# A graph layer's sender gather: twelve of 216 columns off GpSimd instead of eight, by other engines

## The chip, the cores and the metric

The kernel runs on one core of one Trainium2 chip. The metric is the device time of one execution in microseconds (us). Before the change it is 5406.63 us, the median of three runs (5404.42 to 5407.09). The engines are named as in the profile: PE is TensorE, DVE VectorE, ACT ScalarE, POOL GpSimd, SP SyncE (which here only issues DMAs).

## The reference

A graph of 12,500 nodes with 64 features and 412,500 edges, sorted by receiver (`dst`), goes through two layers, each with a layer norm and relu ahead of it and a residual around it. The first is a gated MLP over the edge features, summed by receiver. The second is attention over the edges:

```
s_proj = x @ Ws + bs ; r_proj = x @ Wr + br        # 4 heads of 16
se = s_proj[senders] ; re = r_proj[receivers]      # senders = src
logits = einsum('ehd,d->eh', mish(se + re), aw) + ab
alpha  = softmax of logits over the edges of one receiver
out    = segment_sum(alpha[..., None] * se, receivers)
```

What matters here is `s_proj[senders]`: 412,500 rows of 64 floats, each from a node that nothing orders.

## The kernel before, in words

The program has an edge stage (the MLP), a node stage (`update_nodes`, which makes `s_proj` in device memory and a transposed copy of it on chip, `sT`, 64 partitions by 12,544 nodes), the attention loop, and a last stage that merges states across partitions.

In the attention each of 128 partitions owns a run of 3,224 consecutive edges. A chunk takes 24 edges of each partition (the last two take 16); there are 135 chunks, with buffers in threes (`B = 3`). Column k of a chunk is one edge per partition, 128 edges. Its sender rows are a 128 x 64 tile, and there are three ways to bring it:

- GpSimd issues one indirect DMA per column (L1101), with the node numbers from the tile `idx`. This is the rule.
- "Picks" (`PATTERN`): the rows of one column are fetched one by one, 128 DMAs of 256 bytes, into the tile `fetched`. SyncE issues five of the eight groups of 16 rows (L1059) and ScalarE three (L1216). Before each group the 16 addresses are read from the on-chip tile `picks` into registers by one register load. ScalarE later copies the column into its place (L1255).
- "Copies" (`COPIED`): VectorE copies the column's nodes from `sT` into the tile `turned`, one 64 x 1 column per node (L1296), in groups of 16 with a register load each; TensorE transposes it (L1161) and ScalarE places it (L1260).

The order is written out by hand. Nine chunks make a round (`ROUND = 3` bodies of three chunks), and rounds are repeated 14 times in a hardware loop of each engine; three chunks stand ahead of it and six behind it. `PATTERN` and `COPIED` say which of the nine chunks lose a column to picks and copies: 6 and 2 of the 216. The groups of a round are spread evenly over its nine chunks by `part`; `LEAD` and `COPY_LEAD` say how many columns are worked ahead of the round.

Per chunk, VectorE multiplies (mish, L1352), copies its lot of nodes, computes the receiver part (L1308 to L1319), adds the senders (L1333, which gives z), and then runs the softmax's scans. ScalarE issues the next chunk's index copy (idx, L1186), its lot of row DMAs, tanh of z (L1192), the two exponentials (L1237, L1238), a spread of the decay (L1241), the other steps of mish (L1198, L1200), some placements, and the states (L1263, L1264), for which it waits for VectorE's end of the chunk. TensorE spreads the next chunk's keep flags (L1133), computes the logits (L1142) and turns a copied column. SyncE loads receivers (L1038, behind VectorE's L1312), stores states (L1043) and fetches its lot. GpSimd's gather of chunk c + 3 waits for `se_used` of chunk c, behind L1375.

The index tiles `picks` and `copied` are loaded by SyncE in the node stage, one DMA of single words per column (L777), ahead of the writes of the `s_proj` table (L784).

Of the kernel before, what the change touches and what calls it, by code (L numbers as in the profile page):

```python
# [23 lines left out]
F = 64  # L24
# [40 lines left out]
ACT_ROWS = [(ahead, j, g) for ahead, j in COMING for g in range(SHARE, P // GANG)]  # L65
SP_FIRST = [(0, j, g) for j in range(LEAD) for g in range(SHARE)]
ACT_FIRST = [(0, j, g) for j in range(LEAD) for g in range(SHARE, P // GANG)]
COPIED = [(0, 2), (2, 2)]
NCOPY = len(COPIED)
COPY_LEAD = 1  # L70
COPIES = SB * NCOPY + COPY_LEAD
COPY_ROWS = [(ahead, j, g) for ahead, j in [divmod(COPY_LEAD + k, NCOPY) for k in range(NCOPY)] for g in range(P // GANG)]
COPY_FIRST = [(0, j, g) for j in range(COPY_LEAD) for g in range(P // GANG)]
# [25 lines left out]
class Body:  # L99
# [14 lines left out]
    def picks(self, b):  # L114

        if isinstance(self.s, int) and (self.s < 0 or self.chunk(b) == CA - 1):
            return False
        return (self.u, b) in PATTERN
# [4 lines left out]
    def copies(self, b):  # L123

        if isinstance(self.s, int) and (self.s < 0 or self.chunk(b) >= CA - 2):
            return False
        return (self.u, b) in COPIED

    def copy(self, b):
        return self.s * NCOPY + COPIED.index((self.u, b))  # L130

    def others(self, b):

        return self.picks(b) + self.copies(b)

    def landed(self, b):

        if isinstance(self.s, int) and self.s < 0:
            return 16 * TA
        every = sum(at[1] == b for at in PATTERN + COPIED)  # L140
        here = sum(at[1] == b and at[0] <= self.u for at in PATTERN + COPIED)
        if isinstance(self.s, int) and self.chunk(b) >= CA - 2:
            here += TA - TL - ((self.u, b) in PATTERN) - ((self.u, b) in COPIED)
        return self.s * (16 * (TA * ROUND - every)) + 16 * (TA * (self.u + 2) - here)
# [12 lines left out]
def copied_column(j):  # L157

    return TA - 1 - (COPIED[j] in PATTERN)


def copied_edges(m):

    s, j = divmod(m, NCOPY)
    u, b = COPIED[j]
    return Body(s, u).chunk(b) * TA + copied_column(j)

# [536 lines left out]
def update_nodes(nc, R, A, D, gathered0):  # L704


    with ExitStack() as ctx:
# [54 lines left out]
        edges = [(R["picks"], [column_of(m) for m in range(PICKS)]), (R["copied"], [copied_edges(m) for m in range(COPIES)])]  # L762

        @block.sync
        def _(sp):
# [7 lines left out]
            for tile, first in edges:  # L773
                for m, at in enumerate(first):
                    column = A["src"][at::RUN]
                    even = column.shape[0] // GANG
                    sp.dma_start(tile[0:even, m, :], column[0:even * GANG].rearrange("(g q) -> g q", q=GANG), allow_slow_non_contiguous=True)\  # L777
                        .then_inc(picks_in, 16)
                    if column.shape[0] < P:
                        sp.dma_start(tile[even:even + 1, m, 0:GANG - 1], column[even * GANG:P - 1].rearrange("(g q) -> g q", g=1),  # L780
                                     allow_slow_non_contiguous=True).then_inc(picks_in, 16)
# [4 lines left out]
            sp.wait_ge(picks_in, 16 * sum(1 + (at + (P - 1) * RUN >= E) for _, first in edges for at in first))  # L786
# [147 lines left out]
def attention(nc, R, A, D, gathered0, state_rows, states_in):  # L934

    with ExitStack() as ctx:
# [56 lines left out]
        copied = sem("copied")  # L993
# [8 lines left out]
        act_turn = sem("act_turn")  # L1002
# [116 lines left out]
        def _(pe):  # L1119
# [17 lines left out]
            def logits(c):  # L1137

                w = width(c)
                by_dim = narrow(mish, w).rearrange("p (h d) t -> p d h t", h=H)  # L1140
                for d in range(HD):
                    last = nc.tensor.matmul(lg_ps(w), scaled[:, d, :], by_dim[:, d, :, :], start=d == 0, stop=d == HD - 1)  # L1142
                last.then_inc(lg_ready, 1)

            def body(at, last=False):
                for b in range(B):
                    c = at.chunk(b)
                    pe.wait_ge(mish_ready, c + 1)
                    if not isinstance(c, int):
                        pe.sem_inc(pe_turn, 1)  # L1150
                    if not (last and b + 1 >= B):
                        spread_keep(c + 1)
                    logits(c)
                    ahead, b2 = at.after(b + 2)
                    if not (last and b + 2 >= B) and ahead.copies(b2):
                        m, j = ahead.copy(b2), COPIED.index((ahead.u, b2))
                        pe.wait_ge(copied, m + 1)
                        pe.sem_inc(pe_turn, 1)
                        pe.wait_ge(copy_placed, m + 1)
                        pe.sem_inc(pe_turn, 1)  # L1160
                        nc.tensor.transpose(turn_bank[:, 0:F], turned[j][:, :], R["ident"][0:F, 0:F]).then_inc(copy_turned, 1)  # L1161
# [13 lines left out]
        def _(act):  # L1175
# [26 lines left out]
            def registers(name):  # L1202
                return [act.alloc_register(f"{name}_{q}") for q in range(GANG)]

            def fetch(s, pieces):

                for ahead, j, g in pieces:
                    m = (s + ahead) * NPICK + j
                    if g == SHARE and not (isinstance(m, int) and m < NPICK):
                        act.wait_ge(placed, m + 1)  # L1210
                        act.sem_inc(act_turn, 1)
                    rows_at = registers(f"own{'' if isinstance(s, int) else 's'}{ahead}_{j}_{g}")
                    act.reg_load(rows_at, R["picks"][g:g + 1, bass.ds(m, 1), :].rearrange("a i q -> a (i q)"))
                    for q in range(GANG):
                        at = act.snap(rows_at[q], donate=True, min_val=0, max_val=(NN - 1) * 4 * F)
                        act.dma_start(fetched[j][g * GANG + q:g * GANG + q + 1, :].bitcast(u8), s_bytes[:, bass.ds(at, 4 * F)]).then_inc(fetched_in[j], 16)  # L1216

            def body(at, last=False):
                if at is FIRST:
                    lots = [part(ACT_FIRST, b, B) for b in range(B)]  # L1220
                elif isinstance(at.s, int) and at.s == SB:
                    lots = [[] for b in range(B)]
                else:
                    lots = [part(ACT_ROWS, at.u * B + b, ROUND * B) for b in range(B)]
                ahead_s = 0 if at is FIRST else at.s
                for b in range(B):
# [6 lines left out]
                    fetch(ahead_s, lots[b])  # L1233
# [22 lines left out]
                    if not (last and b + 2 >= B) and ahead.copies(b2):  # L1256
                        j = COPIED.index((ahead.u, b2))
                        wait(act, se_used, c)
                        act.wait_ge(copy_turned, ahead.copy(b2) + NCOPY + 1)
                        nc.scalar.activation(se[b2][:, copied_column(j), :], turn_bank[:, 0:F], ACT.Copy).then_inc(copy_placed, 1)  # L1260
# [20 lines left out]
        def _(dve):  # L1281
# [3 lines left out]
            def copy(s, pieces):  # L1285

                for ahead, j, g in pieces:
# [4 lines left out]
                    nodes = [dve.alloc_register(f"copy{'' if isinstance(s, int) else 's'}{ahead}_{j}_{g}_{q}") for q in range(GANG)]  # L1292
                    dve.reg_load(nodes, R["copied"][g:g + 1, bass.ds(m, 1), :].rearrange("a i q -> a (i q)"))
                    for q in range(GANG):
                        at = dve.snap(nodes[q], donate=True, min_val=0, max_val=NN - 1)
                        last = nc.vector.tensor_copy(turned[j][:, g * GANG + q:g * GANG + q + 1], R["sT"][:, bass.ds(at, 1)])  # L1296
                    if g == P // GANG - 1:
                        last.then_inc(copied, 1)

            def receivers(at, b, more=True):  # L1300
# [4 lines left out]
                hold, new = rneg(w), narrow(rnew, w)  # L1305
# [15 lines left out]
            def add_senders(at, b, more=True):  # L1321
# [7 lines left out]
                if at.copies(b):  # L1329
                    dve.wait_ge(copy_placed, at.copy(b) + 2)  # L1330
# [4 lines left out]
            def body(at, last=False):  # L1335
                if at is FIRST:
                    copy_lots = [part(COPY_FIRST, b, B) for b in range(B)]
                elif isinstance(at.s, int) and at.s == SB:
                    copy_lots = [[] for b in range(B)]
                else:  # L1340
                    copy_lots = [part(COPY_ROWS, at.u * B + b, ROUND * B) for b in range(B)]
                for b in range(B):
# [4 lines left out]
                    sums, dens = narrow(wse, w).rearrange("p (h d) t -> p h d t", h=H), narrow(dse, w)  # L1347
# [4 lines left out]
                    nc.vector.tensor_tensor(narrow(mish, w), rneg(w), narrow(t1, w), ALU.mult).then_inc(mish_ready, 1)  # L1352
# [32 lines left out]
                    do(nc.vector.tensor_tensor_scan(work_ps[:, 0:F * w], work_ps[:, 0:F * w], flat(narrow(wse, w)), 0.0, ALU.mult, ALU.add))  # L1385
# [184 lines left out]
def gnn_program(nc, A, out):  # L1570
# [8 lines left out]
    with ExitStack() as ctx:  # L1579
# [11 lines left out]
        for name, shape, dt in [("sT", [F, NN], f32), ("copied", [P // GANG, COPIES, GANG], i32), ("bias", [F, 1], f32)]:  # L1591
# [32 lines left out]
```

## Time and profile before

| | |
|---|---|
| median of three runs | 5406.63 us |
| profiled execution, own time | 5402.85 us |
| its span | 5401.0 us |
| GpSimd gathers of the loop's line L1101 | 3100 (2024 into `se`, 1012 into `r_se`, 64 ahead of the loop) |
| VectorE busy, share | 4344.4 us, 80% |
| GpSimd busy, share | 3544.2 us, 66% |
| ScalarE busy, share | 2573.8 us, 48% |

The edge stage fills the first 1090 us or so, the attention runs from about 1345 to 5265 us. Register, branch, semaphore and DMA-issuing instructions are not counted as busy. A GpSimd gather's duration is the time GpSimd takes to issue it, not that of its transfer. "Issue" as the reason of an idle spell means that the engine waited for nothing that the profile shows.

### The profile page before, as it was taken

To read this page: it belongs to the slowest core of one execution; us is meant where nothing else is said; L and a number is where in the kernel's file an instruction comes from. 1 tells how busy PE (TensorE), PEld (TensorE's weight loads), DVE (VectorE), ACT (ScalarE), POOL (GpSimd) and SP (SyncE) were. 2 spreads that over 40 slices of the span, in tenths; PEclk is the share of its full clock that TensorE was granted. 3 is DMA by queue.
4 is the path that set the end of the run, shared out by engine and by line. 5 is a ranking of instruction groups with operands and counts; after the bars stand their busy time and mean duration, and the time that the engine had idled before them with its cause. 6 is when DMAs were issued, how large, how long until landed. Compare 5 with 4: busy or idle time off the path is not lost. (4 is left out here: it accounts for less than half of the span.)

```text
span 5401.0 us, 87509 instructions
## 1 busy us (share of the span) xinstructions
PE 2074.6 (38%) x13723; PEld 1324.3 (25%) x13723; DVE 4344.4 (80%) x7930; ACT 2573.8 (48%) x3381; POOL 3544.2 (66%) x3640
## 2 busy tenths in 40 slices
PE   8999999935122222122222222222222222222220
PEld 3444444423122122122122122122122112122220
DVE  6999998863688888888888888888888888888872
ACT  7999999912334434433433433433433433433440
POOL 2444430067777777777777777777777777777756
PEclk9999999955555555556565555556556565556555
DMA  8888888731333333333333333333333333333322
GB/s 216 266 260 265 263 262 268 251 56 43 82 90 78 90 90 77 90 90 78 90 90 78 89 90 78 90 90 81 86 90 79 88 90 77 90 90 89 78 69 51
DMA packets 334408, 630.20 MB, mean 117 GB/s; under 512 B 135533, under 2 KB 139142, under 8 KB 333712
## 3 DMA queue, kind: packets, MB, share of 16 engines
q1 hardware_dynamic: 208608, 501.64, 28.8%
q0 software_dynamic: 116528, 123.71, 12.8%
q14 instruction: 428, 3.51, 0.2%
q10 hardware_dynamic: 8832, 1.15, 0.1%
q8 instruction: 12, 0.20, 0.0%
HBM read 391.04 MB, written 235.04 MB: 116 GB/s over the span
## 5 line engine op out<-in xcount | busy, mean ns | idle before, releaser
L1101 POOL DMA_INDIRECT se<-s_proj,idx x2024 | 1912.1, 945 | 617.5 <-issue 612.4
L1133 PE MATMUL held_ps<-r_keep,ident 128*128 (+2 forms) x935 | 205.0, 361 | 3007.3 <-DVE mish L1352 2981.2
L1192 ACT ACTIVATE t<-held_ps 128x1536 f32<-128x1536 f32 x135 | 194.9, 1444 | 2180.3 <-DVE held_ps L1333 2180.3
L1101 POOL DMA_INDIRECT r_se<-s_proj,idx x1012 | 955.3, 944 | 308.7 <-issue 301.1
L1133 PEld LDWEIGHTS held_ps<-r_keep,ident 128*128 128x128 bf16 x935 | 68.4, 119 | 3098.3 <-issue 2921.5
L1142 PEld LDWEIGHTS heads_bank<-mish,scaled 128*128 128x128 f32 x4320 | 742.9, 267 | 22.4 <-DVE mish L1352 10.7
L1142 PE MATMUL heads_bank<-mish,scaled 128*128 128x96 f32 (+1 forms) x4320 | 726.5, 349 | 10.5 <-DVE mish L1352 10.5
L1296 DVE COPY turned<-r_sT 64x1 f32 x3712 | 434.2, 146 | 323.8 <-issue 323.8
L523 DVE TENSOR_TENSOR_SCAN sums<-keepb,sums,msg 128x1024 f32<-128x1024 bf16 x201 | 472.6, 2351 | 32.1 <-DVE msg L514 27.3
L458 ACT ACTIVATE hidden<-h_ps,r_b1g 128x1024 f32<-128x1024 f32 x404 | 459.3, 1137 | 7.0 <-PE h_ps L402 6.9
L1315 DVE TENSOR_TENSOR_SCAN held_ps<-held_ps,rnew 128x1536 f32<-128x1536 f32 x135 | 452.2, 3350 | 4.6
L1385 DVE TENSOR_TENSOR_SCAN work_ps<-work_ps,wse 128x1536 f32<-128x1536 f32 x135 | 452.2, 3350 | 4.6
L413 PE MATMUL v_ps<-hidden,r_w2g 64*64 64x512 f32 x1616 | 440.3, 612 | 15.9 <-issue 1.9
L414 PE MATMUL g_ps<-hidden,r_w2g 64*64 64x512 f32 x1616 | 440.1, 618 | 0.0
L402 PE MATMUL h_ps<-edges,r_w1g 64*64 64x512 f32 x3232 | 433.9, 595 | 13.9 <-DMA r_w1g<-in_L_gnn_G 7.8
L663 POOL DMA_INDIRECT nodes<-in_dst,block x102 | 167.2, 1639 | 366.5 <-DVE block L554 335.3
L1308 DVE SCALAR_TENSOR_TENSOR rnew<-held_ps,rs 128x1536 f32<-128x1536 f32 x135 | 370.9, 2748 | 25.7 <-DMA rs<-sums 12.8
L465 ACT ACTIVATE value<-v_ps,b 128x512 f32<-128x512 f32 x404 | 281.3, 696 | 73.1 <-PE v_ps L413 67.5
L514 DVE SCALAR_TENSOR_TENSOR msg<-gate,value 128x1024 f32<-128x1024 f32 x202 | 246.5, 1220 | 74.2 <-ACT gate L468 70.8
L1352 DVE TENSOR_TENSOR mish<-held_ps,t 128x1536 f32<-128x1536 f32 x135 | 236.2, 1750 | 78.6 <-issue 43.2
L424 PEld LDWEIGHTS tr_ps<-r_ident,sums 128*128 128x128 f32 x1616 | 211.0, 194 | 339.8 <-issue 199.7
L424 PE MATMUL tr_ps<-r_ident,sums 128*128 128x128 f32 x1616 | 288.0, 301 | 13.0 <-DVE sums L523 7.8
(224 smaller groups left out, 4624.4 us busy)
## 6 DMA issues: line engine op xcount, KB each, us to landing
states<-arows SPq DMA_DIRECT2D x133, 864.0 KB
fetched<-s_proj SPq DMA_DIRECT2D x6960, 0.2 KB
edges<-in_edge_attr SPq DMA_DIRECT2D x202, 512.0 KB, 5.0
sums<-rows SPq DMA_DIRECT2D x402, 256.0 KB
rs<-sums SPq DMA_DIRECT2D x133, 768.0 KB, 5.3
fetched<-s_proj ACTq DMA_DIRECT2D x4176, 0.2 KB
keepb<-keep SPq DMA_DIRECT2D x404, 128.0 KB, 3.9
se<-s_proj,idx POOLq DMA_INDIRECT x2024
```

The lines of the kernel that those rows point to most:

```text
L402: last = nc.tensor.matmul(h_ps[u][units, s, :], R["w1g1"][feats, units], edges[m][feats, half], start=True, stop=True)
L413: last_v = nc.tensor.matmul(v_ps[out, :], R["w2g2"][0:F, :], hid[0:F, s, :], start=True, stop=True)
L414: last_g = nc.tensor.matmul(g_ps[out, :], R["w2g2"][F:2 * F, :], hid[F:2 * F, s, :], start=True, stop=True)
L424: last = nc.tensor.transpose(tr_ps[:, k, j * P:(j + 1) * P], cols[:, 4 * k + j, :], R["ident"][:, :])
L458: nc.scalar.activation(hidden[u][:, :, :], h_ps[u][:, :, :], ACT.Silu, bias=R["b1g1"][:, :]).then_inc(hidden_ready, 1)
L523: nc.vector.tensor_tensor_scan(sums[m][:, :], keepb[m][:, :], msg[m % 2][:, :], carry, ALU.mult, ALU.add).then_inc(scanned, 1)
L1101: pool.indirect_dma_start(out=se[b][:, k, :], out_offset=None, in_=D["s_proj"], in_offset=bass.IndirectOffsetOnAxis(ap=node[:, k:k + 1], a ...
L1142: last = nc.tensor.matmul(lg_ps(w), scaled[:, d, :], by_dim[:, d, :, :], start=d == 0, stop=d == HD - 1)
L1296: last = nc.vector.tensor_copy(turned[j][:, g * GANG + q:g * GANG + q + 1], R["sT"][:, bass.ds(at, 1)])
L1308: nc.vector.scalar_tensor_tensor(new, hold, 1.0, rs[b][:, 0:w, :].rearrange("p k f -> p f k"), ALU.subtract, ALU.mult).then_inc(rnew_ready, 1)
L1315: nc.vector.tensor_tensor_scan(held_ps[:, 0:F * w], held_ps[:, 0:F * w], flat(new), 0.0, ALU.mult, ALU.add)\
L1385: do(nc.vector.tensor_tensor_scan(work_ps[:, 0:F * w], work_ps[:, 0:F * w], flat(narrow(wse, w)), 0.0, ALU.mult, ALU.add))
```

## The change

It takes twelve of the 216 sender columns of a round off GpSimd, where the kernel before takes eight. Picks go from six to four and are fetched by SyncE alone, all eight groups; ScalarE issues no row DMA any more. Copies go from two to eight: six by ScalarE, as one-column activations in the place where its row DMAs were, and two by VectorE. Copies come in groups of 32 nodes with one register load of 32 instead of groups of 16. To make room on chip the tile `mish` is replaced by `t1` (written in place), and `rnew` and `wse` become one tile `products`. Four more gathers are left out per round, and two more in the six chunks behind the loop.

```diff
-PATTERN = [(0, 0), (0, 2), (1, 0), (1, 2), (2, 0), (2, 2)]
+PATTERN = [(0, 0), (1, 0), (1, 2), (2, 1)]
-LEAD = 3
-SHARE = 5
+LEAD = 2
+SHARE = P // GANG
-ACT_ROWS = [(ahead, j, g) for ahead, j in COMING for g in range(SHARE, P // GANG)]
-COPIED = [(0, 2), (2, 2)]
+CGANG = 32
+COPIED = [(0, 0, "act"), (0, 1, "dve"), (0, 2, "act"), (1, 0, "act"), (1, 1, "act"), (1, 2, "act"), (2, 0, "dve"), (2, 2, "act")]
-COPY_LEAD = 1
+COPY_LEAD = 4
...
+def own_copies(eng):
+    mine = [j for j in range(NCOPY) if COPIED[j][2] == eng]
+    lead, n = sum(j < COPY_LEAD for j in mine), len(mine)
+    first = [(0, j, g) for j in mine[:lead] for g in range(P // CGANG)]
+    rows = [(ahead, mine[k], g) for ahead, k in [divmod(lead + k, n) for k in range(n)] for g in range(P // CGANG)]
+    return first, rows
...
-        rnew = sb("rnew", [P, F, TA])
+        products = sb("products", [P, F, TA])
-        mish = sb("mish", [P, F, TA])
-        wse = sb("wse", [P, F, TA])
...
             # tensor, behind the logits of a chunk
+                        for j in ahead.copies(b2):
+                            pe.wait_ge(copied[COPIED[j][2]], copies_done(ahead.s, j))
+                            pe.wait_ge(copy_placed, ahead.s * NCOPY + j + 1)
+                            nc.tensor.transpose(turn_bank[:, 0:F], turned[j][:, :], R["ident"][0:F, 0:F]).then_inc(copy_turned, 1)
...
             # scalar
                 act.wait_ge(z_ready, c + 1)
+                wait(act, lg_ready, c)
                 nc.scalar.activation(narrow(t1, w), rneg(w), ACT.Tanh, scale=0.5).then_inc(mish_steps, 1)
-            def fetch(s, pieces):
+            def copy(s, pieces):
                 for ahead, j, g in pieces:
+                    m = (s + ahead) * NCOPY + j
+                    if g == 0:
+                        act.wait_ge(copy_turned, m + 1)
+                    nodes = [act.alloc_register(...) for q in range(CGANG)]
+                    act.reg_load(nodes, R["copied"][g:g + 1, bass.ds(m, 1), :].rearrange("a i q -> a (i q)"))
+                    for q in range(CGANG):
+                        at = act.snap(nodes[q], donate=True, min_val=0, max_val=NN - 1)
+                        last = nc.scalar.activation(turned[j][:, g * CGANG + q:g * CGANG + q + 1], R["sT"][:, bass.ds(at, 1)], ACT.Copy)
+                    if g == P // CGANG - 1:
+                        last.then_inc(copied["act"], 1)
...
             # vector
-                    nc.vector.tensor_tensor(narrow(mish, w), rneg(w), narrow(t1, w), ALU.mult).then_inc(mish_ready, 1)
+                    nc.vector.tensor_tensor(narrow(t1, w), rneg(w), narrow(t1, w), ALU.mult).then_inc(mish_ready, 1)
```

VectorE's copy differs only in the group's size. The index tile `copied` grows from 29 to 116 columns and `picks` shrinks from 87 to 58; both are loaded as before.

## Rows read from the trace of the kernel before

**Rows 1.** The page, part 1: busy us, share of the span, instructions of each engine.

```profile
PE 2074.6 (38%) x13723; PEld 1324.3 (25%) x13723; DVE 4344.4 (80%) x7930; ACT 2573.8 (48%) x3381; POOL 3544.2 (66%) x3640
```

**Rows 2.** Waits, all engines, 1500 to 5000 us: us, times, longest.

```profile
ACT t L1192 <- DVE held_ps L1333: 1965.0, 122, 17.8
POOL se L1101 <- issue: 566.3, 1856, 0.3
...
DVE dse L1374 <- ACT heads_bank L1237: 46.1, 122, 0.4
```

**Rows 3.** Timeline of GpSimd, 2994 to 3255 us: start, duration, gather [idle before].

```profile
2994.06 0.95 POOL L1101 DMA_INDIRECT r_se<-s_proj,idx  x1 [0.30 <-issue]
...
3253.95 0.94 POOL L1101 DMA_INDIRECT r_se<-s_proj,idx  x1 [0.30 <-issue]
```

**Rows 4.** Timeline of VectorE (one row TensorE's), the loop's turn.

```profile
3015.15 1.76 DVE L1352 TENSOR_TENSOR mish<-held_ps,t 128x1536 f32<-128x1536 f32 x1 [0.24 <-DVE nlast L1386]
...
3018.27 1.86 DVE L1296 COPY turned<-r_sT 64x1 f32 x16 [1.36 <-issue]
3018.52 4.91 PE L1142 MATMUL heads_bank<-mish,scaled 128*128 128x96 f32 x32
...
3021.34 1.86 DVE L1296 COPY turned<-r_sT 64x1 f32 x16 [1.20 <-issue]
...
3047.18 1.76 DVE L1352 TENSOR_TENSOR mish<-held_ps,t 128x1536 f32<-128x1536 f32 x1 [3.28 <-issue]
...
3307.08 1.76 DVE L1352 TENSOR_TENSOR mish<-held_ps,t 128x1536 f32<-128x1536 f32 x1 [3.27 <-issue]
```

**Rows 5.** Timeline of VectorE behind its only load of one register.

```profile
1152.25 0.28 DVE L924 SCALAR_TENSOR_TENSOR r_base<-half_ps,r_mhot,r_base 128x64 f32 x1 [1.11 <-issue]
```

**Rows 6.** Timeline of ScalarE and its DMA queue, one chunk.

```profile
3014.39 0.27 ACT L1180 ACTIVATE knegf<-r_keep 128x96 f32 x1
3014.56 0.24 ACT L1255 ACTIVATE r_se<-fetched 128x64 f32<-128x64 f32 x1
...
3016.59 0.45 ACTq L1216 DMA_DIRECT2D fetched<-s_proj  x1
3016.60 0.21 ACT L1186 ACTIVATE idx<-r_src 128x24 int32 x1
...
3033.25 1.45 ACT L1192 ACTIVATE t<-held_ps 128x1536 f32<-128x1536 f32 x1 [16.44 <-DVE held_ps L1333]
3035.60 0.26 ACT L1237 ACTIVATE heads_bank<-exin 128x96 f32<-128x96 f32 x1 [0.90 <-DVEq L1372]
```

**Rows 7.** Waits of SyncE's DMA queue, 1500 to 5000 us.

```profile
SPq L1038 <- DVE rnew L1312: 301.0, 82, 5.8
```

**Rows 8.** Timeline of SyncE's DMA queue, turns with four and with three pieces.

```profile
2910.32 0.37 SPq L1038 DMA_DIRECT2D rs<-sums  x1
...
2915.09 24.98 SPq L1059 DMA_DIRECT2D fetched<-s_proj  x64
2940.38 0.36 SPq L1038 DMA_DIRECT2D rs<-sums  x1
...
2945.65 18.45 SPq L1059 DMA_DIRECT2D fetched<-s_proj  x48
```

**Rows 9.** Timeline ahead of the loop: SyncE's loads, VectorE's projections, GpSimd's last scatter.

```profile
1096.85 62.12 SPq L777 DMA_DIRECT2D r_picks<-in_src  x84
...
1164.82 20.02 SPq L777 DMA_DIRECT2D r_copied<-in_src  x28
...
1187.39 1.88 SPq L784 DMA_DIRECT2D s_proj<-sr  x3
...
1227.53 1.28 DVE L896 TENSOR_TENSOR sr<-pr_ps,r_bsr 128x512 f32<-128x512 f32 x2 [26.93 <-DMA sums<-sr,r_start]
...
1319.69 1.28 DVE L896 TENSOR_TENSOR sr<-pr_ps,r_bsr 128x512 f32<-128x512 f32 x2 [6.30 <-PE pr_ps L821]
...
1341.88 0.97 POOL L799 DMA_INDIRECT sums<-sr,r_start  x1 [0.30 <-issue]
```

More of the change, by code:

```diff
@@ L125, in copies @@
         if isinstance(self.s, int) and (self.s < 0 or self.chunk(b) >= CA - 2):
[L126 to L130, printed above, removed]
+            return []
+        return [j for j, at in enumerate(COPIED) if at[:2] == (self.u, b)]
     def others(self, b):
-        return self.picks(b) + self.copies(b)
+        return self.picks(b) + len(self.copies(b))
     def landed(self, b):
@@ L142, in landed @@
         if isinstance(self.s, int) and self.chunk(b) >= CA - 2:
-            here += TA - TL - ((self.u, b) in PATTERN) - ((self.u, b) in COPIED)
+            here += TA - TL - sum(at[:2] == (self.u, b) for at in PATTERN + COPIED)
         return self.s * (16 * (TA * ROUND - every)) + 16 * (TA * (self.u + 2) - here)
@@ L785, in _ @@
             sp.wait_ge(src_in, 48)
-            sp.wait_ge(picks_in, 16 * sum(1 + (at + (P - 1) * RUN >= E) for _, first in edges for at in first))
+            sp.wait_ge(picks_in, 16 * sum(1 + (at + (P - 1) * RUN >= E) for _, _, first in edges for at in first))
             for b in range(SR):
@@ L992, in attention @@
         placed = sem("placed")
-        copied = sem("copied")
+        copied = {name: sem(f"copied_{name}") for name in sorted({at[2] for at in COPIED})}
         copy_turn = sem("copy_turn")
@@ L1154, in body @@
                     ahead, b2 = at.after(b + 2)
[L1155 to L1161, printed above, removed]
+                    if not (last and b + 2 >= B):
+                        for j in ahead.copies(b2):
+                            pe.wait_ge(copied[COPIED[j][2]], copies_done(ahead.s, j))
+                            pe.sem_inc(pe_turn, 1)
+                            pe.wait_ge(copy_placed, ahead.s * NCOPY + j + 1)
+                            pe.sem_inc(pe_turn, 1)
+                            nc.tensor.transpose(turn_bank[:, 0:F], turned[j][:, :], R["ident"][0:F, 0:F]).then_inc(copy_turned, 1)
             pe.sem_inc(copy_turned, NCOPY)
@@ L1200, in soften @@
                 nc.scalar.activation(t, t, ACT.Tanh, scale=-1.0).then_inc(mish_steps, 1)
-            def registers(name):
-                return [act.alloc_register(f"{name}_{q}") for q in range(GANG)]
-            def fetch(s, pieces):
+            def copy(s, pieces):
                 for ahead, j, g in pieces:
[L1208 to L1216, printed above, removed]
+                    m = (s + ahead) * NCOPY + j
+                    if g == 0:
+                        act.wait_ge(copy_turned, m + 1)
+                        act.sem_inc(copy_turn, 1)
+                    nodes = [act.alloc_register(f"copy{'' if isinstance(s, int) else 's'}{ahead}_{j}_{g}_{q}") for q in range(CGANG)]
+                    act.reg_load(nodes, R["copied"][g:g + 1, bass.ds(m, 1), :].rearrange("a i q -> a (i q)"))
[4 more added lines that the diff above has]
+                        last.then_inc(copied["act"], 1)
@@ L1232, in body @@
                         index(c + B, b)
-                    fetch(ahead_s, lots[b])
+                    copy(ahead_s, copy_lots[b])
                     if not (last and b + 1 >= B):
@@ L1255, in body @@
                         nc.scalar.activation(se[b2][:, TA - 1, :], fetched[j][:, :], ACT.Copy).then_inc(placed, 1)
[L1256 to L1260, printed above, removed]
+                    if not (last and b + 2 >= B):
+                        for j in ahead.copies(b2):
+                            wait(act, se_used, c)
+                            act.wait_ge(copy_turned, ahead.s * NCOPY + j + NCOPY + 1)
+                            nc.scalar.activation(se[b2][:, copied_column(j), :], turn_bank[:, 0:F], ACT.Copy).then_inc(copy_placed, 1)
                     states = rows[b][:, 0:w, 0:H * HE].rearrange("p t (h e) -> p t h e", e=HE)
@@ L1291, in copy @@
                         dve.sem_inc(copy_turn, 1)
-                    nodes = [dve.alloc_register(f"copy{'' if isinstance(s, int) else 's'}{ahead}_{j}_{g}_{q}") for q in range(GANG)]
+                    nodes = [dve.alloc_register(f"copy{'' if isinstance(s, int) else 's'}{ahead}_{j}_{g}_{q}") for q in range(CGANG)]
                     dve.reg_load(nodes, R["copied"][g:g + 1, bass.ds(m, 1), :].rearrange("a i q -> a (i q)"))
-                    for q in range(GANG):
+                    for q in range(CGANG):
                         at = dve.snap(nodes[q], donate=True, min_val=0, max_val=NN - 1)
-                        last = nc.vector.tensor_copy(turned[j][:, g * GANG + q:g * GANG + q + 1], R["sT"][:, bass.ds(at, 1)])
-                    if g == P // GANG - 1:
-                        last.then_inc(copied, 1)
+                        last = nc.vector.tensor_copy(turned[j][:, g * CGANG + q:g * CGANG + q + 1], R["sT"][:, bass.ds(at, 1)])
+                    if g == P // CGANG - 1:
+                        last.then_inc(copied["dve"], 1)
             def receivers(at, b, more=True):
@@ L1304, in receivers @@
                 w = width(c)
-                hold, new = rneg(w), narrow(rnew, w)
+                hold, new = rneg(w), narrow(products, w)
                 dve.wait_ge(rs_in[b], at.i * 16 + 16)
@@ L1336, in body @@
                 if at is FIRST:
-                    copy_lots = [part(COPY_FIRST, b, B) for b in range(B)]
+                    copy_lots = [part(own_copies("dve")[0], b, B) for b in range(B)]
                 elif isinstance(at.s, int) and at.s == SB:
@@ L1340, in body @@
                 else:
-                    copy_lots = [part(COPY_ROWS, at.u * B + b, ROUND * B) for b in range(B)]
+                    copy_lots = [part(own_copies("dve")[1], at.u * B + b, ROUND * B) for b in range(B)]
                 for b in range(B):
```

40 lines of the change are left out of this document (20 added, 20 removed).

## The prediction, made before the result was known

> **What bounds the kernel now.** I read the page's busy shares first [rows 1]: VectorE 80%, GpSimd 66%, nobody else over 48%. Neither is full, so busy time alone names no bound; the waits have to.
>
> In the waits of the loop [rows 2] GpSimd's 1856 idle spells ahead of a gather into `se`, 566.3 us, are "issue" and none longer than 0.3 us: it never waits for anybody. Its timeline [rows 3] shows the same gather at a fixed distance. From the first to the second row lie exactly 208 gathers and 259.89 us, 1.2494 us each: one round of nine chunks. GpSimd is saturated.
>
> VectorE waits for little too: over the whole loop 46.1 us for ScalarE's exponentials, and for gathers next to nothing [rows 2]. Its own timeline [rows 4] gives the round between the two multiplications that follow an idle of some 3.3 us (the loop's branch): 3047.18 to 3307.08, 259.90 us. So two engines take the same round of 259.9 us. An edit to one of them alone gains nothing; the change has to shorten both.
>
> ScalarE idles 1965.0 us in 122 spells before its tanh [rows 2], and part of that idle is not empty: its own row DMAs are issued there [rows 6]. SyncE waits 301.0 us for VectorE [rows 7] in the 3500 us looked at, 22 us a round: nearly full as well.
>
> **The change part by part.** A round is nine chunks of 24 sender columns, 14 rounds.
>
> GpSimd. Off it are 4 + 8 = 12 columns a round instead of 6 + 2 = 8, so it issues 204 gathers: 204 x 1.2494 = 254.9 us, 5.0 less. Fourteen rounds save 56 gathers, the six chunks after the loop two more (six columns off there, four before): 58 x 1.2494 = 72.5 us. Nothing hides a gather, so this is the most the change can give while GpSimd is never idle.
>
> VectorE. It still copies two columns, 256 one-column copies a round, but in 8 pieces of 32 instead of 16 of 16. In [rows 4] 16 copies take 1.86 us, and from one piece to the next it is 3.07 us, so 1.2 us go to fetching the sixteen addresses into registers. Sixteen pieces cost 16 x 3.07 = 49.1 us and leave 259.9 - 49.1 = 210.8 us of other work. A new piece is 32 x 0.115 = 3.68 us and one load of 32 registers. No row shows such a load. Below it is the same 1.2 us; above, twice that, 2.4 us, as if the two old loads stood one behind the other. The nearest row is a load of a single register [rows 5], ahead of which VectorE idles 1.11 us, which speaks for a price that hardly grows; but that gap holds other register work as well, so I take the middle, 1.8 us. Then 8 x (3.68 + 1.8) = 43.8 us and the round 254.6 us; the ends are 249.8 and 259.9. Up to a load of 1.83 us GpSimd's 254.9 us is the longer of the two. (The Trainium skill, "DMA: Bandwidth & Descriptors", section "Latency and other measured facts", gives a register load a floor of about 600 ns; of our 1.2 us that would leave 0.6 us that grows with the registers, an estimated 1.8 us for 32 and a round of 254.6 us. No row here separates floor and growth.)
>
> ScalarE loses 18 of the 48 pieces by which rows are fetched (288 DMA issues a round) and gains six columns of 128 copies, in 24 pieces of 32: two or three a chunk (2, 3, 3, three times over). They stand where the DMAs stood: behind idx, before the tanh that waits for VectorE's z. In [rows 6] idx ends at 3016.81 and the tanh starts at 3033.25 after an idle of 16.44 us; behind it the exp still finds 0.90 us of idle. A late tanh up to that costs nothing; beyond it exp is late, and VectorE stands for it microsecond for microsecond. What one copy costs no row shows. Below it is VectorE's pace for the same copy with the same address arithmetic, 0.115 us. Above, it is a copy of 64 columns from on-chip memory, 0.24 us, less 63 columns at the slope of the exp (0.26 us, 96 columns) and the tanh (1.45 us, 1536): 0.83 ns each, so 0.188 us, as if no copy overlapped the next. In [rows 6] knegf starts 0.17 us before the next copy and itself lasts 0.27 us, so neighbours overlap by 0.10 us, and 0.188 - 0.10 is under 0.115. I take 0.115. The first load lies behind the state copies, as the first DMA is issued at 3016.59, ahead of idx; the two others take 1.8 us each. Three pieces end at 3016.8 + 96 x 0.115 + 3.6 = 3031.4. VectorE's shorter piece (5.5 us for 6.14) brings the tanh to 3032.6, exp's slack the limit to 3033.5. It fits by 2.1 us, as long as a copy stays under 0.136 us. In the round's first chunk VectorE has no piece and the limit is 3033.25 - 6.14 + 0.9 = 3028.0; two ScalarE pieces end at 3026.0.
>
> (Against this speaks the Trainium skill, "Perfetto Trace Analysis", section "DVE / Act Engine Instruction": ScalarE may not prefetch its next operand until the current instruction has executed, which falls heaviest on small on-chip copies. Read as adding to the start-to-start distance, it leads to the fourth case below. The 0.17 us from knegf to the copy, both from on-chip memory, already contains whatever it costs there.)
>
> The tanh now also waits for the logits of the chunk before, since its tile doubles as mish. Their matmuls follow the multiplication at once and VectorE needs some 18 us from it to z [rows 4, 6], so this hides; uncovered, it would hold tanh and exp. Sharing the products tile adds no wait: all its writers and readers are on VectorE, in order. TensorE waits for each copied column behind its logits, with the next chunk's keep matmuls queued behind it and VectorE's receiver step waiting for those. ScalarE's columns are complete a chunk before they are turned; VectorE's in the same chunk, about 7.3 us after the multiplication starts, while the matmuls still run (to 8.3 us in [rows 4]). ScalarE places 12 columns a round instead of 8, 0.24 us each at most: 1 us in nine chunks, in front of a wait for VectorE.
>
> SyncE fetches 32 pieces of 16 rows instead of 30. By [rows 8] a turn with three pieces takes 18.45 + 5.27 us from load to last row, one with four 24.98 + 4.77; with the step to the next load (0.3 us) 24.0 and 30.1, and 3.3 us for the loop's branch, as on VectorE. New: four threes and five fours, 96 + 150.5 + 3.3 = 249.8 us. The same for the old round (six threes, three fours) gives 237.6 us and 22 idle, as the waits say. SyncE stays 5.1 us under the new round. Behind a late fetch queue the next receiver load and the states store; both are needed two chunks later.
>
> Ahead of the loop SyncE loads 174 columns of indices instead of 116: 87 more at 20.02/28 and 29 fewer at 62.12/84 [rows 9], +40.8 us. Its first table write moves from 1187.39 to 1228.2, and VectorE's fifth projection, at 1227.53, waits for that write to land, some 3 us late. The last projection, 1319.69 + 1.28, moves along to about 1324; GpSimd scatters without a gap until 1342.85 and needs that block seven scatters earlier, at 1334. Hidden with 10 us to spare; uncovered it would be 3.
>
> **The sum.** The profiled execution took 5402.85 us (span 5401.0), 3.8 under the median. GpSimd as the bound: 5402.85 - 72.5 = 5330.4, with 3.8 us 5334 on the median. VectorE (254.6) and GpSimd (254.9) are so near each other that uneven chunks and the first three, where ScalarE has four pieces each, will cost a little: I add 3 us. 5337.
>
> **The rivals.**
> 1. ScalarE somewhat slow: 0.136 to 0.15 us a copy. At 0.146 the six chunks of three pieces lose 0.9 us each, 5.3 us a round, and VectorE is back at 259.9. For it: ScalarE's copy in this form is in no row. Against: the overlap in [rows 6]. Between, about 5370; at its worst some 5410.
> 2. VectorE's load of 32 costs 2.4 us: its round stays 259.4 to 259.9, GpSimd runs ahead and waits. Only the tail's gain is left, 5400 to 5407. The change then moves gathers off an engine that no longer binds.
> 3. SyncE saturates: 0.02 us more a row puts 512 rows over 259.9 us and the fetched columns come late, 5405 to 5430. Against: its row distance hardly varies (18.45 and 24.98 us for 48 and 64).
> 4. ScalarE takes 0.188 us a copy, no overlap, and becomes the chain: three pieces end at 3016.8 + 18.0 + 3.6 = 3038.4, 4.9 late in six chunks, and the first chunk 2.6 late: 32 us a round, 254.6 + 32 = 286.6, 26.7 over now, 14 rounds +374: 5781 on the median. It decides from 0.146 us on.
>
> **How the numbers follow.** Forecast 0.60, rival one 0.13, two 0.10, three 0.05, four 0.12. Differences under 0.2% (10.8 us) are about what a measurement of this kernel can't tell from none. Faster beyond that: the forecast and most of rival one, 0.72; within: rival two and a part of one and three, 0.14; slower 0.14. The range goes from 5328, where GpSimd's gathers are all that counts, to 5407, the end of rival two; outside lie rival four and the worse half of one and three. The likeliest case alone: 5330 to 5350.
>
> **What would show it.** GpSimd's gathers 58 fewer (3042 in the loop's line), still 1.25 us apart without a gap; rounds of 254.9 us; VectorE's idle before its copies near 1.8 us, and small waits for the gathers where it now has none. ScalarE's copies 0.115 us apart, with idle left before tanh. Wrong if exp waits move from ScalarE to VectorE, if gathers show gaps longer than 0.3 us, or if SyncE no longer waits.

## The result and the profile after

On the chip of the comparison the change takes 5386.31 us (median of 6 runs, 5384.40 to 5388.25) against 5406.80 us before (6 runs): ratio 0.9963, 95% interval 0.9950 to 0.9976, some 20 us where about 70 were forecast. A second comparison on another chip gave 5385.78 against 5405.07 us, 0.9963 again (0.9949 to 0.9977). The profiled execution took 5385.44 us, its span 5383.6, each 17.4 us less than for the profiled execution of before.

The page of the changed kernel, parts 1 and 5 (engine busy times; then line, engine, operation, tiles, count, busy us, mean ns, idle before):

```profile
PE 2096.6 (39%) x13810; PEld 1338.2 (25%) x13810; DVE 4337.8 (81%) x7930; ACT 3718.3 (69%) x14575; POOL 3492.2 (65%) x3582
...
L1108 POOL DMA_INDIRECT se<-s_proj,idx x1996 | 1886.6, 945 | 616.7 <-issue 612.3
L1221 ACT ACTIVATE turned<-r_sT 64x1 f32 x11136 | 1139.3, 192 | 565.1 <-issue 565.1
...
L1108 POOL DMA_INDIRECT r_se<-s_proj,idx x982 | 927.3, 944 | 337.4 <-issue 336.8
```

GpSimd has 58 instructions fewer than in [rows 1], and its gathers are the 3042 that were foretold: 1996 and 982 in the two groups, and as before 64 ahead of the loop. ScalarE has taken over 11136 one-column copies. VectorE's busy time has hardly moved: 4344.4 to 4337.8 us.

Where the time stands now is read from the waits of the loop, 1500 to 5000 us (us in total, times, longest), all engines:

```profile
POOL se L1108 <- issue: 568.1, 1842, 0.8
...
ACT t L1200 <- DVE held_ps L1340: 369.7, 122, 7.1
POOL r_se L1108 <- issue: 317.0, 915, 3.5
DVE turned L1303 <- issue: 275.3, 150, 2.6
...
DVE dse L1381 <- ACT heads_bank L1244: 44.5, 118, 0.4
...
DVE products L1315 <- PE held_ps L1140: 24.2, 13, 1.9
...
DVE rlast L1326 <- DVE held_ps L1322: 7.0, 14, 0.5
```

In [rows 2] no gather idled longer than 0.3 us; now some idle up to 0.8 us ahead of `se`, and up to 3.5 ahead of `r_se`. GpSimd has become an engine that waits; the profile does not name what for. VectorE waits for no gather: no such row is in its list. It waits for ScalarE's exp no more than before (44.5 against 46.1 us). The one new entry of weight in its list is 1.9 us once a round, for the keep matmuls.

SyncE's queue, same stretch; it waits somewhat over a third as long as in [rows 7], but it still waits:

```profile
SPq L1045 <- DVE products L1319: 112.0, 40, 4.0
```

GpSimd's timeline, 2980 to 3270 us, the gather with the longest idle (start, duration, idle before):

```profile
3154.09 0.94 POOL L1108 DMA_INDIRECT r_se<-s_proj,idx  x1 [3.46 <-issue]
```

VectorE's timeline through one turn of the loop, and the same multiplication one round later:

```profile
3013.22 1.76 DVE L1359 TENSOR_TENSOR t<-held_ps,t 128x1536 f32<-128x1536 f32 x1 [0.23 <-DVE nlast L1393]
3017.35 3.70 DVE L1303 COPY turned<-r_sT 64x1 f32 x32 [2.37 <-issue]
...
3044.98 1.76 DVE L1359 TENSOR_TENSOR t<-held_ps,t 128x1536 f32<-128x1536 f32 x1 [3.16 <-issue]
3048.59 2.79 DVE L1315 SCALAR_TENSOR_TENSOR products<-held_ps,rs 128x1536 f32<-128x1536 f32 x1 [1.85 <-PE held_ps L1140]
...
3303.79 1.76 DVE L1359 TENSOR_TENSOR t<-held_ps,t 128x1536 f32<-128x1536 f32 x1 [3.18 <-issue]
```

The round is 3303.79 - 3044.98 = 258.81 us, 1.1 less than in [rows 4], where 5 less were needed to bring it to GpSimd's 254.9. The piece of 32 copies idles 2.37 us behind its load, where a piece of 16 idled 1.36 or 1.20: one load of 32 registers costs nearly as much as the two of 16 whose place it takes. And in the round's first chunk, which has no piece now, the receiver step comes so early that it stands 1.85 us for the keep matmuls, which the copies used to cover.

The trace also has the register loads themselves, as instructions of their own (`TENSOR_LOAD`; count, then the shortest, median and longest in ns). VectorE's one load of a single register and its loads of 16 in the kernel before, then its loads of 32 now:

```profile
L921 DVEq TENSOR_LOAD <-r_mcol x1: 556/556/556, 1151.2 to 1151.2; - x1
L1293 DVEq TENSOR_LOAD <-r_copied x232: 1096/1102/1119, 1387.6 to 5099.2; - x116
```

```profile
L1300 DVEq TENSOR_LOAD <-r_copied x116: 2098/2103/2128, 1390.0 to 5086.0; - x116
```

So one register takes 0.56 us, sixteen take 1.10 and thirty-two 2.10. Of the idles ahead of copies (1.20 and 1.36, now 2.37 us) all but 0.1 to 0.3 us is the load.

ScalarE, one chunk with three pieces, from the second on:

```profile
3020.92 3.23 ACT L1221 ACTIVATE turned<-r_sT 64x1 f32 x32 [1.97 <-issue]
3026.10 1.27 ACT L1221 ACTIVATE turned<-r_sT 64x1 f32 x12 [1.96 <-issue]
...
3031.16 1.45 ACT L1200 ACTIVATE t<-held_ps 128x1536 f32<-128x1536 f32 x1 [1.55 <-DVE held_ps L1340]
3033.51 0.25 ACT L1244 ACTIVATE heads_bank<-exin 128x96 f32<-128x96 f32 x1 [0.90 <-DVEq L1379]
```

Thirty-two copies take 3.23 us, 0.101 us each, and 1.96 or 1.97 us of load precede a later piece. The tanh still idles 1.55 us for VectorE: ScalarE holds nobody up.

The ends of the scan: the first four multiplications and the last seven, of before and then of after (count, durations in ns, first and last start):

```profile
L1352 DVE TENSOR_TENSOR mish<-held_ps,t x4: 1757/1758/1758, 1385.6 to 1483.5; 128x1536 f32<-128x1536 f32 x4
...
L1352 DVE TENSOR_TENSOR mish<-held_ps,t x7: 1225/1758/1758, 5094.2 to 5241.6; 128x1536 f32<-128x1536 f32 x5, 128x1024 f32<-128x1024 f32 x2
```

```profile
L1359 DVE TENSOR_TENSOR t<-held_ps,t x4: 1757/1758/1758, 1388.1 to 1490.6; 128x1536 f32<-128x1536 f32 x4
...
L1359 DVE TENSOR_TENSOR t<-held_ps,t x7: 1225/1758/1758, 5084.1 to 5222.8; 128x1536 f32<-128x1536 f32 x5, 128x1024 f32<-128x1024 f32 x2
```

By these starts the whole scan splits like this: ahead of it +2.5 us (not shown to be the change's: in the profile of the second comparison the changed kernel's scan begins at 1384.4, 1.2 us earlier than here in the kernel before); its first three chunks 97.9 to 102.5, +4.6 (ScalarE has four pieces in each); the 125 chunks from there to the first of the last seven, 3610.7 to 3593.5, -17.2; the last six steps 147.4 to 138.7, -8.7. The sum is -18.8 at the last multiplication, and -17.4 at the end of the span. Of the 72.5 us by which GpSimd has less to do, the rounds return 17.

### The profile page after: what moved, and what is told of

Same layout as the page of the kernel before. It is cut to its first block and busy times, and to the rows that moved or that the text cites. A ratio compares the mean times of both kernels' runs of the same rounds, so it can differ in the third digit from the quotient of the medians.

```text
span 5383.6 us, 103085 instructions
## 1 busy us (share of the span) xinstructions
PE 2096.6 (39%) x13810; PEld 1338.2 (25%) x13810; DVE 4337.8 (81%) x7930; ACT 3718.3 (69%) x14575; POOL 3492.2 (65%) x3582
## 5 line engine op out<-in xcount | busy, mean ns | idle before, releaser
L1108 POOL DMA_INDIRECT se<-s_proj,idx x1996 | 1886.6, 945 | 616.7 <-issue 612.3
L1221 ACT ACTIVATE turned<-r_sT 64x1 f32 x11136 | 1139.3, 192 | 565.1 <-issue 565.1
L1108 POOL DMA_INDIRECT r_se<-s_proj,idx x982 | 927.3, 944 | 337.4 <-issue 336.8
L1149 PEld LDWEIGHTS heads_bank<-t,scaled 128*128 128x128 f32 x4320 | 744.3, 267 | 21.6 <-DVE t L1359 9.9
L1149 PE MATMUL heads_bank<-t,scaled 128*128 128x96 f32 (+1 forms) x4320 | 728.0, 349 | 9.7 <-DVE t L1359 9.7
L1392 DVE TENSOR_TENSOR_SCAN work_ps<-work_ps,products 128x1536 f32<-128x1536 f32 x135 | 452.2, 3350 | 5.1
L1322 DVE TENSOR_TENSOR_SCAN held_ps<-held_ps,products 128x1536 f32<-128x1536 f32 x135 | 452.2, 3350 | 4.6
L1315 DVE SCALAR_TENSOR_TENSOR products<-held_ps,rs 128x1536 f32<-128x1536 f32 x135 | 370.4, 2744 | 50.3 <-PE held_ps L1140 33.7
L1359 DVE TENSOR_TENSOR t<-held_ps,t 128x1536 f32<-128x1536 f32 x135 | 236.3, 1750 | 77.1 <-issue 42.1
```

What stands on the lines that cost most here:

```text
L1108: pool.indirect_dma_start(out=se[b][:, k, :], out_offset=None, in_=D["s_proj"], in_offset=bass.IndirectOffsetOnAxis(ap=node[:, k:k + 1], a ...
L1221: last = nc.scalar.activation(turned[j][:, g * CGANG + q:g * CGANG + q + 1], R["sT"][:, bass.ds(at, 1)], ACT.Copy)
L1315: nc.vector.scalar_tensor_tensor(new, hold, 1.0, rs[b][:, 0:w, :].rearrange("p k f -> p f k"), ALU.subtract, ALU.mult).then_inc(rnew_ready, 1)
L1322: nc.vector.tensor_tensor_scan(held_ps[:, 0:F * w], held_ps[:, 0:F * w], flat(new), 0.0, ALU.mult, ALU.add)\
```

## The experiments

The theory: VectorE bounds the round, because a register load's price grows with its registers; GpSimd ran at almost the same pace before and now has gaps. Rivals: something else in the change (ScalarE, SyncE, the shared tiles) holds the round; or GpSimd's saving is worth nothing. The first four ran on one chip, where before took 5417.87 us; their expected times were set by the 5406.80 us of the first comparison, so it is the ratios that compare.

**Hiding the load.** In VectorE's program the loads and copies stood behind a wait for the multiplication that they don't need. In the changed kernel the wait moves behind them; nothing is left out:

```diff
-                        dve.wait_ge(mish_ready, c + 1)
                         copy(0 if at is FIRST else at.s, copy_lots[b])
+                        dve.wait_ge(mish_ready, c + 1)
```

> The changed kernel (5386 us) with VectorE's piece of copies, its register load included, issued before VectorE waits for its own multiplication instead of behind that wait; nothing is left out. Theory: the changed kernel is bound by VectorE, whose load of 32 registers (some 2.1 us, twice that of 16) stands on its path eight times a round. The load then runs beside the 1.76 us multiplication, VectorE's round of 258.9 us falls by 8 x 1.7 = 13.6 to about 245, and GpSimd's 204 gathers (254.9 us) set the round: 14 x 4.0 = 55 us less, 5333 to 5345. Rival: the round of 258.9 us is set by ScalarE's copies or SyncE's fetches and VectorE merely follows; then 5380 to 5390.

Measured: 5343.16 us, ratio to before 0.9865 (0.9849 to 0.9880). Waits of VectorE and GpSimd, 1500 to 5000 us:

```profile
DVE dse L1381 <- ACT heads_bank L1244: 93.4, 124, 2.6
DVE turned L1303 <- issue: 85.6, 152, 0.8
DVE held_ps L1340 <- DMA se<-s_proj,idx: 62.7, 26, 5.1
...
POOL r_se L1108 <- issue: 273.9, 898, 0.3
```

VectorE's idle ahead of its copies falls from 275.3 to 85.6 us, since the load now runs while the 1.76 us multiplication does. GpSimd's gathers are back at 0.3 us without a gap, and VectorE waits for them. That is the state in which the 72.5 us are earned, and the ratio is worth 73 us; the mean of ten rounds is 255.3 us, GpSimd's 254.9 and a little. ScalarE's copies, SyncE's fetches and the shared tiles are all as in the change, so none of them held the round. The theory holds; this version beats both kernels.

**No copies on VectorE.** The changed kernel with this engine's loads and copies taken out:

```diff
-                    dve.reg_load(nodes, R["copied"][g:g + 1, bass.ds(m, 1), :].rearrange("a i q -> a (i q)"))
-                    for q in range(CGANG):
-                        at = dve.snap(nodes[q], donate=True, min_val=0, max_val=NN - 1)
-                        last = nc.vector.tensor_copy(turned[j][:, g * CGANG + q:g * CGANG + q + 1], R["sT"][:, bass.ds(at, 1)])
...
-                        last.then_inc(copied["dve"], 1)
+                        nc.vector.tensor_copy(turned[j][:, 0:1], R["sT"][:, 0:1]).then_inc(copied["dve"], 1)
```

> The changed kernel without VectorE's copies and register loads: of each column of 128 nodes one copy is left to keep the signals going, so two sender columns a round are wrong. Theory (VectorE binds, GpSimd next): VectorE's round falls by some 47 us, far under GpSimd's 254.9, so the time is the same as with the load moved, 5330 to 5342, and not lower. Rival (ScalarE or SyncE binds): 5375 to 5390. If GpSimd's gathers were not the next bound either, it would be well under 5325.

Measured: 5343.57 us, ratio 0.9864 (0.9849 to 0.9879), the same as with the load hidden. Waits of VectorE and GpSimd:

```profile
DVE held_ps L1335 <- DMA se<-s_proj,idx: 244.5, 65, 7.8
DVE products L1310 <- PE held_ps L1140: 224.1, 123, 1.9
DVE held_ps L1335 <- DMA r_se<-s_proj,idx: 143.1, 29, 7.7
...
POOL se L1108 <- issue: 574.2, 1883, 0.3
```

VectorE now has time to spare and spends it waiting: 387.6 us for gathers, 224.1 for keep matmuls, and 97.7 for ScalarE's exp. No gap between GpSimd's gathers is longer than 0.3 us. So the next bound is GpSimd, and hiding the loads had already reached it.

**The same move in the kernel before.**

```diff
-                        dve.wait_ge(mish_ready, c + 1)
                         copy(0 if at is FIRST else at.s, copy_lots[b])
+                        dve.wait_ge(mish_ready, c + 1)
```

> The kernel before with the same move alone: VectorE's copies and their loads of 16 are issued ahead of the wait for its multiplication; nothing is left out. Theory (two engines with the same round): VectorE's round falls by 9 x 1.1 = 10 us to 250, but GpSimd's 208 gathers stay at 259.75, so 5395 to 5407, no gain to speak of. Rival (VectorE alone bound the kernel before and GpSimd's gathers had room): 14 x 10 = 140 us less, 5265 to 5290.

Measured: 5417.09 us, ratio 0.9999 (0.9990 to 1.0008). VectorE's waits:

```profile
DVE held_ps L1333 <- DMA se<-s_proj,idx: 214.9, 65, 4.7
DVE turned L1296 <- issue: 126.1, 136, 1.2
```

Its idle ahead of the copies goes from 302.2 to 126.1 us, and 214.9 us of waiting for gathers appear where [rows 2] had next to none. An edit to VectorE alone gains nothing, as the prediction said of either engine; the next run asks it of the other.

**Fewer gathers in the kernel before.** The 58 gathers left out, their columns keep what the tile held:

```diff
+SKIP = [(0, 1), (1, 0), (1, 1), (2, 1)]
...
-        return self.picks(b) + self.copies(b)
+        skips = not (isinstance(self.s, int) and (self.s < 0 or self.chunk(b) >= CA - 2)) and (self.u, b) in SKIP
+        return self.picks(b) + self.copies(b) + skips
...
```

> The kernel before with four gathers a round (58 in all) left out and nothing in their place; those columns hold old rows, so the output is wrong. Theory (two engines with the same round): VectorE stays at 259.9 us, so the loop gains nothing and only the six chunks behind it a little, 5390 to 5405. Rival (GpSimd alone bound the kernel before, as the forecast's sum took it): 58 x 1.25 = 72 us less, 5330 to 5340.

Measured: 5397.34 us, ratio 0.9963 (0.9949 to 0.9976): GpSimd's part alone is worth what the whole change is. So the prediction's "An edit to one of them alone gains nothing" did not hold for GpSimd. Waits of VectorE and GpSimd:

```profile
DVE turned L1298 <- issue: 302.2, 271, 1.6
...
POOL r_se L1103 <- issue: 317.0, 912, 2.3
```

VectorE's loads are those of before, and GpSimd waits 317.0 us with gaps of up to 2.3. The last six steps take 138.8 us here, as in the changed kernel, against 147.4 before. That part of the gain is GpSimd's lead: its gathers run further ahead, and once VectorE has no more copies behind the loop, the lead is spent. The 125 chunks before them are 6.4 us shorter than in the kernel before (3604.3 against 3610.7); the other 5 us or so of the 20 are not found, as before was not profiled on this chip.

**Loads of 16 again**, in the changed kernel, on the chip where before took 5405.07 us:

```diff
-                    dve.reg_load(nodes, R["copied"][g:g + 1, bass.ds(m, 1), :].rearrange("a i q -> a (i q)"))
+                    half = g * DGANG % CGANG
+                    dve.reg_load(nodes, R["copied"][g * DGANG // CGANG:g * DGANG // CGANG + 1, bass.ds(m, 1), half:half + DGANG].rearrange("a i q -> a (i q)"))
...
```

> The changed kernel with VectorE's pieces back to 16 copies behind a load of 16 registers, so that it copies in all nine chunks of a round again (16 registers more a round go through two loads where one had them); ScalarE keeps its load of 32. Theory (a load's price grows with its registers, and VectorE is the bound): the second load adds about 1.1 us a piece but each load falls from about 2.3 to 1.2 us, so the loads' sum stays; the chunk without copies, in which 1.9 us of waiting for the keep matmuls stood open, is gone. Within 15 us of the unchanged version of the change on the same chip, rather below it, some 130 us of 5400 below the rival. Rival (the price of a load hardly grows with its registers, as the one-register load of 1.11 us beside the 16-register one suggested): eight loads more a round at 1.2 us, 9.6 us x 14 rounds = 134 us longer than the changed kernel.

Measured: 5429.67 us, ratio 1.0045 (1.0032 to 1.0059), while the unchanged change beside it took 5385.78:

> The changed kernel itself, for a comparison on the same chip as the run beside it. Both theories expect the ratio to before that was measured first, 0.9950 to 0.9976.

44 us apart: neither the 15 of the theory nor the 134 of the rival. VectorE's waits of the run with loads of 16:

```profile
DVE turned L1305 <- issue: 300.6, 269, 1.6
DVE dse L1383 <- ACT heads_bank L1245: 72.0, 120, 2.9
```

Its timeline over one round, and at the exp of the chunk that is looked at below:

```profile
2276.01 1.76 DVE L1361 TENSOR_TENSOR t<-held_ps,t 128x1536 f32<-128x1536 f32 x1 [3.52 <-issue]
...
2538.50 1.76 DVE L1361 TENSOR_TENSOR t<-held_ps,t 128x1536 f32<-128x1536 f32 x1 [3.32 <-issue]
...
2672.39 0.26 DVE L1383 COPY dse<-heads_bank 128x96 f32<-128x96 f32 x1 [2.41 <-ACT heads_bank L1245]
```

The round is 262.5 us, 3.7 longer than the changed kernel's; 13.3 rounds stand in the 3500 us, 13.5 of the changed kernel's. The idle ahead of copies is 22.5 us a round against 20.4: twice as many loads cost a tenth more. That part is the theory's: a load of 16 takes a median of 1.10 us here too. But the exp comes late, 5.4 us of waiting a round against 3.3. Here is where, on ScalarE and on SyncE's queue:

```profile
2659.85 0.98 ACT L1222 ACTIVATE turned<-r_sT 64x1 f32 x9 [1.97 <-issue]
2661.00 2.35 ACT L1222 ACTIVATE turned<-r_sT 64x1 f32 x23 [0.17 <-issue]
2667.65 3.23 ACT L1222 ACTIVATE turned<-r_sT 64x1 f32 x32 [4.30 <-issue]
2670.79 1.43 ACT L1201 ACTIVATE t<-held_ps 128x1536 f32<-128x1536 f32 x1
...
2661.21 0.36 SPq L1046 DMA_DIRECT2D rs<-sums  x1
2661.84 0.38 SPq L1051 DMA_DIRECT2D states<-arows  x1
```

ScalarE's third piece idles 4.30 us instead of 1.97, right behind SyncE's 768 KB load and 864 KB store. It is no single case: from 1500 to 5000 us 13 of ScalarE's 320 loads take 4.1 to 4.7 us, and these begin at most 1.6 us behind one of the two transfers; the other 307 take 1.96 to 1.98 us and begin 8.7 us or more behind. The tanh follows the copies without idle: ScalarE has become late. This happens in one chunk a round; there VectorE has one piece of 16 (3.1 us less work), and waits 2.41 us for the exp, which takes most of that gain away.

**ScalarE without its loads**, to see whether this is the cause:

```diff
-                    act.reg_load(nodes, R["copied"][g:g + 1, bass.ds(m, 1), :].rearrange("a i q -> a (i q)"))
                     for q in range(CGANG):
-                        at = act.snap(nodes[q], donate=True, min_val=0, max_val=NN - 1)
-                        last = nc.scalar.activation(turned[j][:, g * CGANG + q:g * CGANG + q + 1], R["sT"][:, bass.ds(at, 1)], ACT.Copy)
+                        last = nc.scalar.activation(turned[j][:, g * CGANG + q:g * CGANG + q + 1], R["sT"][:, q:q + 1], ACT.Copy)
...
```

> The run with VectorE's loads of 16 again, and ScalarE's copies kept but from fixed addresses: its register loads are left out, so six columns a round hold wrong rows. Why the run with loads of 16 came out 44 us above the change instead of beside it is asked here. Theory (one load of ScalarE a round, issued just behind SyncE's row store and fetch of states, takes 4.3 us instead of 1.97, ScalarE's last copy and with it the exp come late, and VectorE stands 2.0 us a round longer at it): without these loads the wait of VectorE for the exp falls from 72.0 us to some 43 us in the 3500 us looked at, the round from 262.4 to about 260.4 us, and the time by some 28 us, to about 0.9990 to 1.0010 of before. Rival (VectorE's own 16 loads and copies are all of it, the late exp is made up for elsewhere): 1.003 to 1.006 of before, as with the loads.

Measured: 5402.52 us against 5407.52 for before, ratio 0.9991 (0.9982 to 1.0000).

```profile
DVE turned L1302 <- issue: 302.3, 271, 1.6
DVE dse L1380 <- ACT heads_bank L1242: 45.6, 121, 0.4
...
DVE products L1314 <- issue: 5.7, 13, 0.4
DVE mx L1371 <- DVE lgb L1366: 5.3, 13, 0.4
DVE held_ps L1339 <- DVE rlast L1325: 4.4, 13, 0.4
DVE decin L1374 <- DVE step L1373: 2.5, 13, 0.2
```

The late exp is gone and 0.54% of the time with it, 29 us, as expected. So of the 44 us some 29 were ScalarE's loads, nearly all the late one (26.4 us of VectorE's waiting for the exp are gone from the 3500). The other 15 are found in VectorE's rows, against those of the changed kernel: 2.1 us a round more idle ahead of copies (302.3 us / 13.4 rounds less 275.3 / 13.5), 0.8 more in small waits (17.9 / 13.4 less the 7.0 / 13.5 at `rlast`), and 1.8 less at the keep matmuls, which the copies cover again: 1.1 us a round. The rounds themselves are 1.5 us longer (260.4 against 258.9, means of ten), some 20 us in 14 rounds, and the first three chunks, where ScalarE has no loads now, are 5.4 us shorter (97.0 against 102.5): together the 15. So the theory's "the loads' sum stays" was 2.1 us a round off: the idle of two pieces of 16 is 2.8 us, that of one of 32 is 2.55.

## Why the prediction was wrong

- **The step that failed** is VectorE's load: "I take the middle, 1.8 us". It measured 2.37 us of idle ahead of a piece, the upper end of 2.4. In the stretch of [rows 2], with 13.5 rounds in it, the idle ahead of copies is 302.2 us / 13.47 rounds / 16 loads = 1.40 us for 16 registers, and after 275.3 / 13.52 / 8 = 2.55 for 32 (both with spells of 0.3 us between copies, about 0.1 us a load). The pull towards a price that hardly grows came from [rows 5], a gap behind a single register that, as the prediction itself said, holds other register work. The same trace had the clean price: of that gap of 1.11 us the load is 0.56, and a load of 16 is 1.10. A straight line through these two gives an estimated 1.68 us for 32 registers, 1.95 with the 0.27 that stand around a load here, which is already over the 1.83 of the next point. Measured, the load is 2.10 us: it grew by more than that line.
- **What hung on it**: "Up to a load of 1.83 us GpSimd's 254.9 us is the longer of the two". At 2.37 VectorE's round is 8 x (3.70 + 2.37) + 210.8 = 259.4 by the prediction's own sum; 258.81 was measured, and GpSimd's 72.5 us did not count. That the sum comes so near is in part luck. From the end of the multiplication to the receiver step the trace has 52.1 us a round (eight pieces at 6.28 and the 1.85 for the keep matmuls), where this sum has 48.6; but the sixteen old pieces, put at 49.1, had taken 52.7, so that 210.8 was as much too large. With the load hidden the gain is 1.35%, 73 us: the size of GpSimd's term was right, but its bound was not reached.
- **The rival that came true** is the second, with chance 0.10. It was priced 5400 to 5407, "only the tail's gain is left"; measured 5386. Its place was right, its sum too small: the last six steps alone give 8.7 us, and each round is 1.1 us shorter besides. Of the three signs of being wrong that the prediction named, the one that came is that gathers show gaps longer than 0.3 us.
- **Costed at nothing and not free**: the chunk without copies. The prediction let ScalarE's two pieces fit there, and did not ask what else VectorE's copies had covered: 1.9 us a round of keep matmuls, some 25 us over 14 rounds while VectorE is the bound. No run tests this term by itself.
- **Right**: 3042 gathers; ScalarE's pieces, 0.101 us a copy where 0.115 was taken, with tanh and exp slack of 1.55 + 0.90 = 2.45 us for a forecast of 2.1; later loads 1.97 us for 1.8; SyncE still waiting (112.0 us, 8.3 a round; the forecast's 5.1 under a round of 254.9 makes 9.0 under 258.8). The 40.8 us of index loads (some 37 by the two traces) stayed hidden: none of GpSimd's 98 scatters ahead of the scan, which need the projections behind those loads, has a gap over 0.4 us.
- **The page on ScalarE's prefetch** (the Trainium skill, "Perfetto Trace Analysis", section "DVE / Act Engine Instruction"), read as adding to the distance of two copies, does not show here: an instruction lasts 192 ns and the next begins 101 ns after it, so neighbours overlap. Rivals one, three and four did not happen.

## What to carry to other kernels

Where two engines take the same round, the one that gives way less sets the gain. Its unknown price has to be known as well as the work saved on the other: here one load decided over 50 us. A register load belongs ahead of a wait that it doesn't need; behind it, it stood open in full here. Its price is better read from the load's own row than from an idle gap that holds other work too. And when work is taken out of a slot, ask what it covered there.

## What the runs showed of the hardware

- A load of more registers takes longer, and from 16 to 32 its time nearly doubled: on VectorE 0.56 us for one, 1.10 for 16 and 2.10 for 32 (medians), with 1.36 and 2.37 us of idle where the last two stood open behind the multiplication; on ScalarE 1.97 us of idle for 32. The Trainium skill, "DMA: Bandwidth & Descriptors", section "Latency and other measured facts", gives a floor of about 600 ns for a register load; the load of one register agrees with its 0.56 us.
- A load issued while the engine is busy is hidden as long as that instruction lasts: 2.37 us of idle become 0.59 in this row of the version with the copies ahead of the wait.

```profile
2450.26 1.76 DVE L1359 TENSOR_TENSOR t<-held_ps,t 128x1536 f32<-128x1536 f32 x1 [0.23 <-DVE nlast L1393]
2452.61 3.70 DVE L1303 COPY turned<-r_sT 64x1 f32 x32 [0.59 <-issue]
```

- A register load that begins just behind a large transfer of another queue takes longer: 4.30 us of idle instead of 1.97 on ScalarE in the run with loads of 16. In the version with the copies ahead of the wait this befalls 33 of ScalarE's loads from 1500 to 5000 us (3.2 to 5.0 us), some three a round in most of that stretch; VectorE's wait for the exp goes up to 2.6 us, 93.4 us in all, but GpSimd, the bound there, shows no gap. In the kernel before it stood on SyncE's own queue: its 121 loads of 16 in the same stretch that begin within 0.7 us of its receiver load or state store take 3.1 to 4.1 us, the other 283 take 1.13 to 1.22. That the two go together is shown by the rows; which part of the path they share is not.
